# Two-batch groups, exact 128-token tiles and masked keys in a transformer block with product-key experts

### What is the reference?

```python
h = einsum('bpf,df->bpd', patches, W) + b                  # 64 x 92 x 128
h = h + attention(layernorm(h))                            # softmax(Q K^T / 4) V, 8 heads, then Wo
# experts, for xn = layernorm(h), per token and head (8 heads):
q = xn @ W_q                                               # 2 x 8 x 64
sim = einsum('pbnhd,hkpd->pbnhk', q, keys)                 # 2 halves x 8 heads x 64 keys
sx, ix = top_k(sim[0], 16); sy, iy = top_k(sim[1], 16)
scores, pk_idx = top_k(sx[..., :, None] + sy[..., None, :], 16)
w = softmax(scores) * gelu(xn . down_embed[pk_idx])
h = h + sum(w * up_embed[pk_idx])
```

### What was edited?

- Groups are of two sequences (184 columns, 32 groups). The work stands on a line of 128 attention units, each in two half-units (positions), and every part has a position. Unit j still holds four (sequence, head) pairs.
- The tokens after attention are kept as one array and cut into 46 exact tiles, so a group has one or two of them. The tail of group 0 starts at position 10 and its similarity matmuls stand at 14 and 15, which is unit 7.
- Scores: one matmul of 368 columns over all 128 rows for four heads, where each head had one of 92 columns over 32 rows (even and odd heads by zeroed queries). The keys of the other heads are masked to zero in kT (by DVE for the first two groups, four heads at once; by 16-row DMA copies into the already zeroed tile afterwards). There are three score banks and scores are issued two units ahead.
- Values: the transposed probabilities are the weights and V with its column of ones (17 columns) is the moving operand, so the context comes out token by token and the transpose back is gone.
- The top-k work is a list of blocks (6 first-level, 8 second-level for each tile), spread over the units by a plan: at most 4 blocks in each of the first 16 units, about 5.2 in each later one.
- GpSimd subtracts the maxima before it adds the candidate pairs, so the later shift is gone; GELU runs once for six tiles.
- In the first units DVE does copies that ScalarE does later; filler matmuls (keep_warm) stand in TensorE's queue there. For the last tile DVE makes the weights by halves, TensorE adds the heads and DVE multiplies by GELU in transposed form.

The core of the diff:

```diff
-GB = 4
...
-COLS = GB * NP
-TILES = 3
-T0 = [0, 128, COLS - 128]
...
+NB = 2
+GROUPS = BATCH // NB
+UNITS = 2 * NB
+LAST_UNIT = UNITS * GROUPS
...
+NT = TOKENS // 128
+GCOLS = NB * NP
+SETS = [list(range(g * GCOLS // 128, (g + 1) * GCOLS // 128)) for g in range(GROUPS)]
+SET_OF = {t: g for g, tiles in enumerate(SETS) for t in tiles}
+LATE = [list(range(t, t + 3)) for t in range(0, NT - 4, 3)] + [[NT - 4, NT - 3], [NT - 2], [NT - 1]]
+LATE_OF = {t: k for k, tiles in enumerate(LATE) for t in tiles}
+DOWNS = [list(range(t, min(t + 6, NT))) for t in range(0, NT, 6)]
+DOWN_OF = {t: d for d, tiles in enumerate(DOWNS) for t in tiles}
...
+EARLY_FRONTS, FILLED = 2, 10
...
+def plan_blocks():
+    done = [(SIM_POS[t, 1] + 1) // 2 for t in range(NT)]
+    order = ["first"] * 6 + ["second"] * 8
+    todo = [(what, 0, i) for what, i in zip(order, [*range(6), *range(8)])] + [("first", 1, i) for i in range(6)]
+    for t in range(2, NT):
+        todo += [("first", t, i) for i in range(6)] + [("second", t - 1, i) for i in range(8)]
+    rate = (len(todo) - 22) / (LAST_UNIT + 8 - EARLY_SLOTS)
+    ended, j, credit = {}, 0, 0.0
+    while len(BLOCKS) < len(todo):
+        credit = min(credit + (EARLY_RATE if j < EARLY_SLOTS else rate), 8.0)
+        while len(BLOCKS) < len(todo) and credit >= 1:
+            what, t, i = todo[len(BLOCKS)]
+            if what == "first" and j < done[t] or what == "second" and j < ended[t] + 2:
+                credit = 0.0
+                break
+            BLOCKS.append((what, t, i))
+            credit -= 1
+            if (what, i) == ("first", 5):
+                ended[t] = j
+        DVE_UNTIL[j] = len(BLOCKS)
+        j += 1
+plan_blocks()
...
+PV = DK + 1
 
...
+            def place_k(g):
+                n = NB
+                sp.wait_ge(k_copied, g + 1)
+                wait(sp, s_ps, UNITS * (g - 1))
+                for h in range(HEADS):
+                    rows = slice(DK * h, DK * h + DK)
+                    sp.dma_start(kT[g % 2][rows, 0:n, h, :], k_all[rows, 0:n, :]).then_inc(k_placed[g % 2][h // 4], 16)
...
-            def scores(g, G, n):
-                pair, strip = n // 4, n % 4
...
-                    pe.wait_ge(k_ready, g + 1)
-                wait(pe, exp_ready, 8 * g + n - 1)
-                r = 32 * strip
-                for j in range(4):
-                    b, q = 2 * pair + j // 2, (q_even, q_odd)[j % 2][G % 2]
-                    last = mm(S[n % 2][0:NP, j * NP:(j + 1) * NP], q[r:r + 32, b * NP:(b + 1) * NP],
-                              kT[G % 2][r:r + 32, b * NP:(b + 1) * NP], start=True, stop=True)
-                last.then_inc(s_ps, 1)
-            def probs_T(g, n):
-                pe.wait_ge(exp_ready, 8 * g + n + 1)
-                wait(pe, pT_ready, 8 * g + n)
-                for j in range(4):
-                    last = tr(PT[0:NP, j * NP:(j + 1) * NP], probs[n % 2][:, j, :], ident[0:NP, 0:NP])
+                if g < DVE_FRONT:
+                    pe.wait_ge(k_masked, UNITS * g + n + 1)
...
+            def probs_T(j):
+                wait(pe, pT_ready, j)
+                if j < FILLED:
+                    keep_warm(PT, 256)
+                pe.wait_ge(exp_ready, j + 1)
+                for i in range(4):
+                    last = tr(PT[0:NP, i * NP:(i + 1) * NP], probs[j % 2][:, i, :], ident[0:NP, 0:NP])
                 last.then_inc(pT_ps, 1)
 
-            def values(g, G, n):
-                pair, strip = n // 4, n % 4
-                pe.wait_ge(pT_ready, 8 * g + n + 1)
+            def values(g, n):
...
                     pe.wait_ge(v_ready, g + 1)
-                if n % 4 == 0:
-                    wait(pe, cu_ready, 2 * g + n // 4)
-                for j in range(4):
-                    b, h = j // 2, 2 * strip + j % 2
-                    at = (2 * b + h // 4) * NP
-                    last = mm(CT[32 * (h % 4):32 * (h % 4) + 32, at:at + NP],
-                              vx[G % 2][:, 2 * pair + b, h, :], probsT[n % 2][:, j, :], start=True, stop=True)
+                if n % 4 == 0 and 0 < g <= DVE_NORM:
...
+                    pe.wait_ge(ctx_copied, g - DVE_NORM)
+                for i in range(4):
+                    h = 4 * half + i
+                    at = (HEADS * (b % 2) + h) * PV
+                    last = mm(CT[0:NP, at:at + PV], probsT[j % 2][:, i, :], vx[g % 3][:, b, h, :],
+                              start=True, stop=True)
                 last.then_inc(pv_ps, 1)
...
-            def ctx_back(g, pair):
-                pe.wait_ge(cu_ready, 2 * g + pair + 1)
...
+            def tail_center(g):
                 pe.wait_ge(h2T_ready, g + 1)
-                for t in range(TILES):
-                    last = mm(W1[:, t * 128:(t + 1) * 128], h2T[G % 2][:, T0[t]:T0[t] + 128], center[:],
-                              start=True, stop=True)
+                for i, t in enumerate(SETS[g]):
+                    last = mm(W1[:, i * 128:(i + 1) * 128], h2T[:, tile(t)], center[:], start=True, stop=True)
                 last.then_inc(hc2_ps, 1)
...
+            def keep_warm(bank, columns):
+                mm(bank[:, 0:columns], warm[:, 0:128], warm[:, 0:columns], start=True, stop=True)
...
+            def last_heads(half):
+                pe.wait_ge(last_norm, half + 1)
+                for h in range(4 * half, 4 * half + 4):
+                    last = mm(W0[0:NC, 0:128], lnorm[:, h, :], ident[:], start=(h == 0), stop=(h == HEADS - 1))
+                last.then_inc(last_ps, 1)
...
+            def last_outs():
+                one, two = len(LATE) - 2, len(LATE) - 1
+                mm(S1[:, 0:DM], h2T[:, tile(NT - 2)], ident[:], start=True, stop=False)
+                mm(S0[:, 0:DM], h2T[:, tile(NT - 1)], ident[:], start=True, stop=False)
+                last_heads(0)
+                last_heads(1)
+                late_uT(one)
+                pe.wait_ge(uT_ready, one + 1)
+                mm(S1[:, 0:DM], uT[:, 0, :], w_up[:], start=False, stop=True).then_inc(out_ps, 1)
+                pe.wait_ge(last_u, 1)
+                mm(S0[:, 0:DM], uT[0:NC, 1, :], w_up[0:NC, :], start=False, stop=True).then_inc(out_ps, 1)
...
+            def invert_sums(pair):
+                dve.wait_ge(ctx_copied, pair + 1 - DVE_NORM)
+                wait(dve, ctx_ready, pair - 1)
+                dve.reciprocal(rl[pair % 2][:], ctx_raw[pair % 2][:, :, DK]).then_inc(rl_ready, 1)
...
+            def last_weights(t, half):
+                tt, at, h = nc.vector.tensor_tensor, t % NS, slice(4 * half, 4 * half + 4)
+                dve.wait_ge(top_done, 8 * t + 7 + half)
+                dve.wait_ge(cand_exp, t + 1)
+                tt(lsel[:, h], expc[:, at, h], left[:, at, h], ALU.mult).then_inc(last_chain, 1)
+                dve.wait_ge(last_chain, 4 + half)
+                tt(lnorm[:, h], lsel[:, h], rscaled[:, at, h].unsqueeze(2).to_broadcast([128, 4, NC]),
+                   ALU.mult).then_inc(last_norm, 1)
+            def last_product():
+                dve.wait_ge(last_ps, 2)
+                dve.wait_ge(gelT_ready, 1)
+                dve.wait_ge(out_ps, len(LATE) - 2)
+                nc.vector.tensor_tensor(uT[0:NC, 1, :], W0[0:NC, 0:128], gelT[0:NC, :], ALU.mult).then_inc(last_u, 1)
...
+            def early_k(g):
+                dve.wait_ge(k_ps, g + 1)
+                for n in range(UNITS):
+                    b, at, shape = n // 2, COL_HEAD + 4 * (n % 2), [128, 4, NP]
+                    dve.scalar_tensor_tensor(kT[g % 2][:, b, 4 * (n % 2):4 * (n % 2) + 4, :],
+                                             KB(g)[:, b * NP:(b + 1) * NP].unsqueeze(1).to_broadcast(shape),
+                                             cols[:, COL_BK:COL_BK + 1],
+                                             cols[:, at:at + 4].unsqueeze(2).to_broadcast(shape),
+                                             ALU.add, ALU.mult).then_inc(k_masked, 1)
...
+            def early_pT(j):
+                dve.wait_ge(pT_ps, j + 1)
+                wait(dve, pv_ps, j - 1)
+                dve.tensor_copy(probsT[j % 2][:], PT[0:NP, 0:4 * NP].rearrange("p (j q) -> p j q", j=4)).then_inc(pT_ready, 1)
...
+                    if pos == 9:
+                        early_normalise(0)
+                g = j // UNITS - 1
+                if j in INVERT_DEN_AT:
+                    invert_den(INVERT_DEN_AT[j])
+                for i, (what, t, part) in enumerate(BLOCKS[blocks_until(j - 1):blocks_until(j)]):
+                    if i == 2 and j % UNITS == 0 and 0 < g < GROUPS:
+                        (invert_sums if g >= DVE_NORM else early_normalise)(g)
+                    if what == "first":
+                        first_topk(t, part)
+                    else:
+                        second_topk(t, part)
+                if blocks_until(j) - blocks_until(j - 1) <= 2 and j % UNITS == 0 and 0 < g < GROUPS:
+                    (invert_sums if g >= DVE_NORM else early_normalise)(g)
+            summed_den(len(LATE) - 3)
```

(232 more changed lines are left out.)

1165 lines of the change are left out of this document (535 added, 630 removed).

### What did one profiled run look like?

How to read it: one execution, slowest core, us unless ns; L and a number is a source line. 1 busy time by engine, 2 the same in 40 slices (tenths; PEclk the granted TensorE clock), 3 DMA queues, 4 the chain that set the end, 5 groups by cost and what they waited for, 6 DMA issues and landing times.

```text
span 746.4 us, 18966 instructions
## 1 busy us (share of the span) xinstructions
PE 608.2 (81%) x4034; PEld 425.5 (57%) x4034; DVE 626.4 (84%) x5572; ACT 492.0 (66%) x1464; POOL 434.5 (58%) x972
## 2 busy tenths in 40 slices
PE   5999898888888888888898888888888889854322
PEld 4666666566666566666666656655666666533111
DVE  1111149999999999889989999989999998999995
ACT  2454757779787786867777778787587775662322
POOL 1010214485868677584857485857658483759484
PEclk9656979799999998989989899997799995785655
DMA  4000000001010100000010101010000000000000
GB/s 121 21 1 21 1 22 1 23 1 33 1 33 1 32 2 12 22 6 28 0 31 1 32 1 31 0 32 0 4 27 1 12 1 12 2 11 1 11 0 21
DMA packets 10059, 11.55 MB, mean 15 GB/s; under 512 B 1402, under 2 KB 7596, under 8 KB 9900
## 3 DMA queue, kind: packets, MB, share of 16 engines
q1 hardware_dynamic: 9964, 10.61, 4.9%
HBM read 7.59 MB, written 3.01 MB: 14 GB/s over the span
## 4 chain that ended last, share of the span: by engine, by line
PE 61%; ACT 14%; DVE 14%; issue 5%; POOL 4%; DMA 0%; ACTq 0%; SPq 0%; POOLq 0%; DVEq 0%
PE ps L327 13%; PE ps L396 9%; PE ps L285 8%; PE ps L335 7%; PE ps L348 7%; ACT probs L546 4%; DVE sims L744 4%; PE ps L359 3%; DVE best L742 3%; DVE best L747 2%; PE ps L313 2%; PE ps L304 2%; ACT L546 2%; ACT L598 2%; PE ps L292 2%
## 5 line engine op out<-in xcount | busy, mean ns | idle before, releaser
L744 DVE MATCH_REPLACE8 sims<-best,sims 128x64 f32<-128x64 f32 x768 | 152.3, 273 | 0.0
L327 PE MATMUL ps<-kT,q_even 32*92 32x92 f32 x512 | 98.8, 276 | 60.2 <-ACT probs L546 60.2
L776 DVE TENSOR_REDUCE negm<-ps 92x4 f32<-92x368 f32 x128 | 73.4, 578 | 87.3 <-PE ps L327 87.1
L914 POOL TENSOR_TENSOR cand<-best 128x32 f32<-128x32 f32 (+5 forms) x528 | 129.0, 281 | 28.4 <-DVE best L747 28.2
L396 PE MATMUL ps<-w_sim,xn2T 128*128 128x358 f32 x288 | 124.5, 547 | 7.2 <-ACT sims L593 6.6
L546 ACT ACTIVATE probs<-ps,negm 92x92 f32<-92x92 f32 x512 | 128.3, 336 | 2.6 <-DVE negm L776 2.4
L327 PEld LDWEIGHTS ps<-kT,q_even 32*92 32x92 f32 x512 | 66.4, 170 | 108.0 <-ACT probs L546 82.1
L747 DVE MAX8 best<-sims 128x8 f32<-128x64 f32 x768 | 105.2, 292 | 0.0
L593 ACT ACTIVATE sims<-ps 128x358 f32<-128x358 f32 x144 | 68.3, 477 | 54.8 <-PE ps L396 54.0
L742 DVE MAX8 best<-sims 128x8 f32<-128x64 f32 x768 | 103.8, 265 | 0.0
L744 DVE MATCH_VALUE_LOAD sims<-best,sims 128x8 f32 x768 | 103.5, 144 | 0.0
(11 more groups left out here) (107 smaller groups left out, 1337.5 us busy)
## 6 DMA issues: line engine op xcount, KB each, us to landing
xT<-x_dram SPq DMA_DIRECT2D x16, 372.0 KB, 3.0
out_dram<-out_sb SPq DMA_DIRECT2D x32, 64.0 KB, 1.5
out_dram<-out_sb SPq DMA_DIRECT2D x16, 56.0 KB, 1.7
qk<-qkpack_dram SPq DMA_DIRECT2D x1, 768.0 KB
w_tok<-wpack_dram SPq DMA_DIRECT2D x1, 256.0 KB, 2.7
w_att<-wpack_dram SPq DMA_DIRECT2D x1, 256.0 KB, 3.0
center<-wpack_dram SPq DMA_DIRECT2D x1, 64.0 KB, 2.6
ident<-wpack_dram SPq DMA_DIRECT2D x1, 64.0 KB, 2.7
```

The source lines that it names most:

```text
L327: last = mm(S[n % 2][0:NP, j * NP:(j + 1) * NP], q[r:r + 32, b * NP:(b + 1) * NP], kT[G % 2][r:r + 32, b * NP:(b + 1) * NP], start=True, s ...
L744: last = dve.match_replace(out=src, in_to_replace=best[:, t, p, h, 0:8], in_values=src, imm_value=TAKEN)
L776: dve.tensor_reduce(negm[:, n, :], S[n % 2][0:NP, 0:COLS].rearrange("p (j k) -> p j k", j=4), AX_X, ALU.max, negate=True).then_inc(max_rea ...
L914: last = tt(dst, sx, sy, ALU.add)
```

### What were the times without the change?

| | |
|---|---|
| median of 3 runs | 750.14 us (739.9 to 759.03) |
| profiled execution, span | 746.4 us |
| VectorE (DVE) busy | 626.4 us, 84% |
| TensorE matmul (PE) busy | 608.2 us, 81% |
| TensorE weight load (PEld) busy | 425.5 us, 57% |
| ScalarE (ACT) busy | 492.0 us, 66% |
| GpSimd (POOL) busy | 434.5 us, 58% |
| DVE idle time that ended on PE's scores | 87.1 us |

### What did the forecast say?

The prediction took VectorE to bound the kernel: 746.4 minus 47 (start), plus 5 (filling), minus 22 plus 3 (own work), minus 8 (steady), minus 5 (end) is 672 us, stated as 674 us, range 652 to 702.

### Did it help?

The edit saved 11.0% of the run time.

The changed kernel takes 663.87 us, median of 4 runs (662.34 to 665.38), against 747.94 us (739.9 to 759.03). The ratio is 0.8897, with a 95% interval of 0.8836 to 0.8959. The forecast was 674 us with a range of 652 to 702.

What follows compares the result with a forecast made beforehand.

Steps and rivals of the forecast that it cites:

- That VectorE sets the time: Middle of the run, 200 to 600 us: VectorE bounds the kernel, busy 384.5 of 400 us against TensorE's 352.
- The start: Before the first top-k search: fewer units ahead, search begins near 52 us instead of 99.6, 47 us won.
- The filling stretch: The eight units after the first search hold under three blocks each, so 5 us is given back.
- VectorE's own work: VectorE's busy time: two tiles fewer remove 22 us; early copies and masks add about 10, counted as 3.
- The steady stretch: Middle of the run: about 20 us of VectorE idle; lighter TensorE load and scores two units ahead win 8 us.
- TensorE's share: TensorE's score matmuls: estimated 190 us falls to about 110, back transposes go, TensorE under 85% of the pace.
- The end: Last 47 us, VectorE working 37: half of the 10 us behind it should go, 5 us won.
- The other side: Fixed positions wait on TensorE and ScalarE; VectorE's unit stretches over 128 units, ending near 785 us; slower given 0.02.

### Why was the prediction right, and where its steps missed?

The main cause of the measured outcome, 747.94 to 663.87 us, is that VectorE, which does all top-k searches, begins them at 46.1 us and not at 99.6 us. With the changed kernel's first search held back to 100.2 us, by a plan that gives VectorE no top-k work in the first 24 attention units, it took 703.0 us against 663.06 us beside it: 39.9 us, nearly half of the gain. In that pair TensorE's instructions are the same, and VectorE's idle time before the first search is 70.6 against 26.3 us.

That VectorE sets the time. The prediction read this from its 384.5 busy us out of 400 in the middle of the run. It holds. With 176 MAX8 more (22.4 us of VectorE's busy time) the kernel took 26.0 us more. With added filler matmuls, which have no use of their own and made TensorE as busy between 200 and 600 us as it had been (355.3 against 352.0 us), it took 663.97 us, 0.9 us more.

The start, 47 us forecast. It was 53.6 us. The prediction put the first search at 52 us, from a front of 25 us as before and eight units of 3.3 us. Both terms missed, in opposite directions. The first row maximum, which ends the front of a two-sequence group, stands at 14.5 us, not 25; the eight units took (46.06 - 14.45) / 8 = 3.95 us each, not 3.3. That the errors of 10.5 and 5.2 us partly cancel is luck. The idea behind the term, fewer units ahead of the first search, holds: 11 row maxima stand there where 19 stood. But it is only somewhat over half of the start. In the run with the first search held back, the 19th row maximum came at 72.6 us, against 95.6 in the kernel before; these 23 us are 11 of the shorter front and 12 of units that follow each other faster. Two things changed with those units and were not run apart: the work in them and the granted TensorE clock, which was 0.71 from the first row maximum to the first search in the kernel before and is 1.00 now. Nor was the group size changed without the copies that moved to VectorE.

The filling stretch, 5 us given back. It was 7.7 us more of idle VectorE between the first search and 200 us. The third score bank already helps here: with two banks the kernel took 672.72 us, and 7.2 of the 9.7 us stand in this stretch. The plan has only 20 top-k blocks in units 8 to 16, and from 47 to 200 us VectorE waited 7.0 us for scores, 4.8 us, once, for the first tile's candidates from GpSimd, and 1.4 us for a context copy.

VectorE's own work. Forecast were 22 us for the two tiles fewer, less 10 us of early copies of which 3 should count: 19 us. Behind the first search VectorE's busy time fell by 20.8 us (612.7 to 591.9), so the term was nearly right. Before the first search it rose by 5.4 us (13.7 to 19.1): the early masks and copies are 13.6 us, all but 0.9 of it there, and eight row maxima fewer stand against them. The 22 us for two tiles were not run by themselves; that such us count in full is what the added MAX8 show. The pace of these instructions can be read in the trace: 16 MAX8 over 64 elements took 2.11 us, 132 ns each. The Trainium skill, page "VectorE: DVE Perf Modes", section on the TRN2 errata, gives 58 cycles and one per element at 0.96 GHz for a VectorE operation from SBUF to SBUF; an estimate by that page is 122 / 0.96 = 127 ns, and the trace agrees within 4%.

The steady stretch, 8 us forecast. This term was mis-sized: it is 18.7 us. From 200 us to the last 18 us VectorE had idled 19.6 us and idles 0.9 us. The prediction kept more than half of it. Between 200 and 600 us the kernel before waited 8.7 us for scores, 5.8 us for GpSimd, by the profile for its shift of the candidates by the maxima, and 0.8 us for a context copy; of all this 0.5 us, for scores, is left. Its reason is not borne out either. The prediction named TensorE's lighter load; the fillers put back as much load as there had been in that stretch and VectorE idled 0.2 us. Two banks in place of three brought back 1.8 us there. What is left, the even spread of the blocks over the units against the old slot table and the subtraction that moved ahead of the candidates, was not run alone and stays open.

TensorE's share. The prediction's estimate of 190 us for the old score matmuls and 110 us for the new ones fits: they cost 98.8 and 88.9 us and now 103.8. Not counted was that the values grew from 72.9 to 102.7 us, where each head's transposed probabilities are now the weights, with only 17 columns to move. The weight loads of the scores show why one matmul over 128 rows can replace four over 32: a load of 92 columns took 170 ns with 32 rows and 166 ns with 128. The Trainium skill, page "TensorE: Matmul & The Clock Gate", section on LDWEIGHTS, says that the load's time goes with the columns and not with the rows; the trace agrees. In the steady stretch none of this is on the path, as the filler run shows. At the start it may be: between the first row maximum and the first search TensorE is busy for 31.4 of 31.6 us.

The end, 5 us forecast. This step failed in size. From the last top-k instruction to the end 13.6 us passed before (732.8 to 746.4) and 11.6 us now (650.9 to 662.5), 2 us less; VectorE's idle time in the last 16 to 18 us, in which the prediction counted, grew by 1.5 us (8.7 to 10.2). VectorE finishes the last tile's weights at 652.2 us and then waits. The waits of VectorE and TensorE of the changed kernel there:

```profile
DVE uT L999 <- PE ps L608: 6.5, 1, 6.5
```

```profile
PE ps L616 <- POOL u L1218: 7.6, 1, 7.6
```

TensorE's queue holds the outputs of the tiles before, which wait for GpSimd's weights until 650.7 us, and then 16 matmul instructions that add the heads, 2.9 us at a granted clock of about 0.6. Work was moved from VectorE to engines that stand later in the chain.

The balance, from 746.4 to 662.5 us. The start, the steady stretch and VectorE's own work brought 6.6, 10.7 and 1.8 us more than forecast; the filling stretch cost 2.7 us more, and the end brought 6.5 us less (by VectorE's idle time). The steps are off by 28 us together and by 10 us net, so part of the closeness is luck. They sum to 672 us, and with the 4 us by which the prediction sets the median above the profiled execution it should have said 676, not 674; 664 was measured, inside the range either way.

The other side, where fixed positions on TensorE and ScalarE wait for each other and stretch VectorE's unit from 4.7 to 5.6 us, did not appear: VectorE waited 0.5 us in all between 200 and 600 us.

### What carries over to other kernels?

When one engine is over 95% busy in the middle of a run, read what it does before its first real work: here it idled 85.9 us at the start, and the change took 58.9 us of that away. Count the stages that lie ahead of that engine's first work, and time them: both counted here, each for roughly half of the earlier start. In the steady stretch the other engines had time to spare: as much TensorE load as before changed the time by 0.9 us, while giving VectorE its first search 54.8 us later changed it by 40 us. A moved tail must be followed to the last instruction; here work went from VectorE to TensorE at the end, and the end was only 2 us shorter.

### What did the runs show that was not expected?

- The granted TensorE clock was 1.00 in the first 60 us of the changed kernel and 0.71 in the kernel before, and it stayed 1.00 with all filler matmuls taken out (661.69 us, 1.4 us less). TensorE was busy for 57.2 us of the 60 with fillers, 52.9 without, and 50.0 in the kernel before. In the kernel before TensorE was busy for 11.9 of the first 20 us, and the clock was 0.50 from 20 to 30 and from 40 to 60 us, with TensorE busy for 9.0 and 20.0 us there; the changed kernel was busy for 18.0 of its first 20 us, and for 14.7 without the fillers. The runs do not show what made the difference, nor how much of the earlier start it explains.
- Filler matmuls with 60.4 us more of busy time of their own raised TensorE's total by 31.3 us. The spans of matmul groups did not add up to a load here, and VectorE's groups do not either: its eleven largest in the kernel before add up to 879 us, against 626.4 us busy.
- 22.4 us of added VectorE work cost 26.0 us, the further 4 us being idle time, 2.1 us of it before 200 us.
